# The end of the attention stage: who normalises the last tile, when the last sums are inverted, where one residual is added

## The edit

The last of the 64 tiles of probabilities (unit 15, second head, second half of the queries) is multiplied by its inverted sums on VectorE and not on GpSimd, with a semaphore of its own that TensorE waits for ahead of the last transposes. VectorE inverts the sums of unit 15's first head between the two low inputs, and not after both. The residual of sample 2 is added after the copy of the last transposed tile, and not before it.

```diff
-def low_inputs(nc, dve, shared, pair):
+def low_inputs(nc, dve, shared, pair, ahead_of_last=None):
...
     for c in range(CT):
+        if c == CT - 1 and ahead_of_last is not None:
+            ahead_of_last()
         dve.wait_ge(N1.diff_done, done + c + 1)
...
             for q in range(QT):
                 n = 2 * h + q
+                if g == UNITS - 1 and n == 2 * QT - 1:
+                    break
                 row = probs[:, g % PROBS, h, q, :]
                 nc.gpsimd.tensor_scalar(row, row, recip[:, s, n:n + 1], 1.0, ALU.mult, ALU.mult)\
                     .then_inc(norm_ready, 1)
...
                 if g == UNITS - 2:
-                    low_inputs(nc, dve, shared, 0)
-                for h in range(2) if g > 0 else (1,):
-                    invert_sums(g + 1, h)
+                    low_inputs(nc, dve, shared, 0, lambda: invert_sums(UNITS - 1, 0))
+                    invert_sums(UNITS - 1, 1)
+                else:
+                    for h in range(2) if g > 0 else (1,):
+                        invert_sums(g + 1, h)
             if 0 < m < B - 1 and v in (1, 2):
                 add_residual(m - 1, v - 1)
-            if g == UNITS - 1:
-                for part in range(2):
-                    add_residual(B - 2, part)
...
+        n = 2 * QT - 1
+        dve.wait_ge(recip_ready, 2 * UNITS)
+        last = probs[:, (UNITS - 1) % PROBS, 1, QT - 1, :]
+        nc.vector.tensor_scalar(last, last, recip[:, (UNITS - 1) % 2, n:n + 1], None, ALU.mult).then_inc(last_norm, 1)
         take_pT(UNITS - 1)
-        for part in range(2):
-            add_residual(B - 1, part)
+        for m in (B - 2, B - 1):
+            for part in range(2):
+                add_residual(m, part)
         dve.wait_ge(residual_added, B)
         norm1.moments(nc, dve, X, 1)
...
             for h in range(2):
-                pe.wait_ge(norm_ready, 4 * g + 2 * h + 2)
+                if g == UNITS - 1 and h == 1:
+                    pe.wait_ge(norm_ready, 4 * g + 2 * h + 1)
+                    pe.wait_ge(last_norm, 1)
+                else:
+                    pe.wait_ge(norm_ready, 4 * g + 2 * h + 2)
```

More of the change, by code:

```diff
@@ L340, in attention @@
     norm_ready = sem("norm_ready")
+    last_norm = sem("last_norm")
     turned_ready = sem("turned_ready")
```

## What the kernel has to compute

```python
att = jax.nn.softmax(jnp.einsum('nhqc,nhkc->nhqk', q * scale, k * scale), axis=-1)
y = jnp.einsum('nhqk,nhkc->nhqc', att, v)
out = jnp.einsum('co,nos->ncs', Wo, y) + bo[None, :, None]
x = input + out
...
xa = _ln(x, ln1_w, ln1_b)
sx = jnp.concatenate([state[:, i0 + 1][:, None], xa[:, :-1]], axis=1) - xa
xxx = xa + sx * maa_x
t = jnp.tanh(xxx @ maa_w1).reshape(B, L, 5, -1)
```

## Where the time went without the edit

| | before |
|---|---|
| median time, us (runs 120.59 to 123.49) | 120.59 |
| the profiled execution's time, us | 120.72 |
| its span on the slowest core, us | 118.9 |
| span over the eight cores, us | 118.3 to 118.9 |
| PE (TensorE matmul) busy, us | 106.3 |
| DVE (VectorE) busy, us | 88.0 |
| ACT (ScalarE) busy, us | 69.8 |
| POOL (GpSimd) busy, us | 48.0 |
| share of PE in the chain that ended last | 57% |
| share of DVE in it | 21% |

### One profiled run, no edit

How to read it: one execution, slowest core, us unless ns; L and a number is a source line. 1 busy time by engine, 2 the same in 40 slices (tenths; PEclk the granted TensorE clock), 3 DMA queues, 4 the chain that set the end, 5 groups by cost and what they waited for, 6 DMA issues and landing times.

```text
span 118.9 us, 2669 instructions; the slowest of 8 cores (118.3 to 118.9 us)
## 1 busy us (share of the span) xinstructions
PE 106.3 (89%) x936; PEld 70.8 (59%) x940; DVE 88.0 (74%) x213; ACT 69.8 (59%) x216; POOL 48.0 (40%) x103
## 2 busy tenths in 40 slices
PE   5998879999999899997997997989988999889990
PEld 2256646576765556555555753856857798644980
DVE  0345849687877668869769759899799999678852
ACT  4033579688988788867899856333443206524830
POOL 0000155084846653938676700004797795000000
PEclk9999999999999999999999999999999999999999
DMA  3965999700000000000000000000000000000002
GB/s 47 288 152 139 356 288 335 241 0 8 0 8 0 0 0 0 8 0 0 6 3 0 0 6 0 0 0 0 0 0 8 0 0 0 0 0 0 0 6 88
DMA packets 1981, 5.91 MB, mean 50 GB/s; under 512 B 432, under 2 KB 1584, under 8 KB 1840
## 3 DMA queue, kind: packets, MB, share of 16 engines
q1 hardware_dynamic: 1680, 5.40, 15.3%
q10 hardware_dynamic: 288, 0.33, 0.8%
HBM read 5.47 MB, written 0.26 MB: 48 GB/s over the span
## 4 chain that ended last, share of the span: by engine, by line
PE 57%; DVE 21%; ACT 8%; issue 7%; DMA 3%; POOL 2%; DVEq 0%; ACTq 0%
PE psum L690 10%; PE psum L730 8%; PE psum L143 6%; PE psum L710 5%; ACT probs L566 5%; DVE neg_max L453 4%; PE psum L670 3%; DMA X<-x_dram 3%; PE psum L1371 3%; PE psum L660 3%; DVE s L1049 3%; PE psum L1261 2%; DVE xj L971 2%; DVE a L1038 2%; PE psum L1442 2%
## 5 line engine op out<-in xcount | busy, mean ns | idle before, releaser
L387 POOL TENSOR_SCALAR probs<-probs,recip 128x256 f32<-128x256 f32 x64 | 29.6, 481 | 26.1 <-DVE recip L459 26.1
L566 ACT ACTIVATE probs<-psum,neg_max 128x256 f32<-128x256 f32 x64 | 29.7, 476 | 2.4 <-DVE neg_max L453 2.3
L453 DVE TENSOR_REDUCE neg_max<-psum 128x4 f32<-128x1024 f32 x16 | 19.5, 1219 | 2.2 <-PE psum L690 2.2
L730 PE MATMUL psum<-pT,z 128*64 128x256 f32 x128 | 17.2, 391 | 1.7 <-DVE pT L483 1.5
L690 PE MATMUL psum<-cd,qq 64*128 64x256 f32 x128 | 18.0, 397 | 0.4 <-ACT qq L575 0.2
L143 PE MATMUL psum<-idle 128*128 128x512 bf16 x42 | 12.7, 439 | 2.8 <-ACT probs L566 1.2
L730 PEld LDWEIGHTS psum<-pT,z 128*64 128x64 f32 x128 | 8.0, 136 | 9.9 <-issue 5.4
L945 POOL TENSOR_TENSOR rs<-r,s 128x256 f32<-128x256 f32 x15 | 11.5, 773 | 4.7 <-ACT r L1172 2.2
L566 ACT ACTIVATION_READ_ACCUMULATOR probs<-psum,neg_max 128x1 f32 x64 | 13.3, 207 | 0.0
L690 PEld LDWEIGHTS psum<-cd,qq 64*128 64x128 f32 x128 | 11.9, 186 | 2.1 <-issue 0.7
L710 PEld LDWEIGHTS psum<-ident,probs 64*128 64x128 f32 x256 | 9.4, 138 | 6.0 <-issue 5.8
(11 more groups left out here) (146 smaller groups left out, 167.9 us busy)
## 6 DMA issues: line engine op xcount, KB each, us to landing
params_sb<-params_dram SPq DMA_DIRECT2D x1, 3888.0 KB, 14.9
cd<-ctx_dram SPq DMA_DIRECT2D x2, 256.0 KB, 5.9
params_sb<-params_dram SPq DMA_DIRECT2D x1, 322.5 KB, 6.6
params_sb<-params_dram ACTq DMA_DIRECT2D x1, 260.0 KB, 4.4
X<-x_dram SPq DMA_DIRECT2D x1, 256.0 KB, 4.0
out_dram<-X SPq DMA_DIRECT2D x2, 128.0 KB, 1.9
params_sb<-params_dram ACTq DMA_DIRECT2D x1, 65.0 KB, 3.7
state_sb<-state_dram SPq DMA_DIRECT2D x1, 32.0 KB, 1.7
```

The costliest lines, as they stand in the source:

```text
L387: nc.gpsimd.tensor_scalar(row, row, recip[:, s, n:n + 1], 1.0, ALU.mult, ALU.mult)\
L453: nc.vector.tensor_reduce(neg_max[:, g % 2, :], both_scores(g), mybir.AxisListType.X, ALU.max, negate=True)\
L566: nc.scalar.activation(probs[:, g % PROBS, h, q, :], scores(g, h)[:, q * C:(q + 1) * C], ACT.Exp, bias=neg_max[:, s, n:n + 1], accum_out=s ...
L730: ins = nc.tensor.matmul(acc[m % 2][HALF[h]], z[:, m, k, 2 * v + h, :], pT[:, g % 2, h, k, :], start=v == 0 and k == 0, stop=v == HP - 1 a ...
```

## Measured

About level: a run takes 0.33% less time than it did.

The median went from 120.69 us (10 runs of before) to 120.36 us (10 runs of after); the ratio is 0.9967 with a 95% interval of 0.9956 to 0.9978, a gain of 0.27 to 0.53 us. In some executions of every kernel here one or more cores took over 2 us longer, most of them at a lower granted clock; the ratios leave these executions out (the medians of the others are 120.63 and 120.30 us), and as the profiled one of after was among them by its core 4, its core 2, which was not touched, is shown.

A forecast was written before the change was run, and what follows sets the result against it. The prediction took a relay between TensorE, VectorE and ScalarE in the last unit to bound the kernel. Its one term, -0.23 us for TensorE's wait for GpSimd, led to 120.35 us, range 119.95 to 120.75 us.

The forecast's parts named there:

- a relay from engine to engine: End of attention, last unit: TensorE, VectorE and ScalarE follow one another; a gain at the head arrives nearly in full.
- the wait of the second half of the transposes for GpSimd: Last unit's transposes on TensorE: only their second half waited, 0.23 us for the fourth tile; this wait goes.
- the end of the low products: TensorE, last unit: the first transposes cannot start before it, at 66.90 us; the rest of GpSimd's 0.75 us stays hidden.
- The term of the sum: Last unit's transposes: the removed wait for GpSimd's fourth tile, -0.23 us or 0.2%, was the whole sum.
- ScalarE's table load: Ahead of the last copy: over at 67.64 us, it would hold back more than a copy start near 67.65 us.
- The moved residual: VectorE after the last copy: its 0.47 + 0.42 us fits into the 1.27 us that VectorE idled.
- the earlier inversion and the tile on VectorE: Last unit: GpSimd's three remaining tiles done by 66.6 us, VectorE's by 66.9, both before the second half's start near 67.2.
- The fear that the inversion between the low inputs would delay the low products: Slower case: low products delayed 0.15 us, moved residual overrunning as much, no wait recovered, about 120.9 us; no separate chance given.

## Looking back

### Why the prediction was right, and what it sized too small

The main cause is that TensorE no longer stands still between the two halves of the last sixteen transposes: they took 1.02 us before and 0.72 after, and the start of the last residual, counted from the low products, moved from 4.22 to 3.91 us. The kernel gained 0.33 us between medians, 0.27 to 0.53 by the interval.

- The prediction read the end of attention as a relay from engine to engine, in which what is gained at the head arrives at the end nearly in full. It held: 0.31 us won in the stage, 0.27 us found at the end as a mean over the cores, 0.33 us in the time.
- It named the wait of the second half of the transposes for GpSimd as the only time to be won, and the end of the low products as the bound behind it. Both held: in the profile after, the sixteen transposes follow the low products in one row, and the chain that ended last no longer passes through GpSimd. In three kernels that had the last tile ready 1.09, 1.36 or 1.40 us after the low products began the stage was the same to 0.01 us, so making the tile still earlier brought nothing.
- The term of the sum was a little small: 0.23 us against 0.30. The 0.23 us was the idle time recorded ahead of the second half's weight loads. By the single instructions of the traces the matmuls lost more: the ninth of the sixteen transposes began 0.56 us after the first in before (66.84 to 67.40 us) and 0.30 us in after (66.18 to 66.48), and the half behind the stop took 0.46 us against 0.42: its second pair began 0.11 us after its first, the later pairs 0.06 apart. The stop costs what the whole group takes longer, and this could be read ahead: the sixteen transposes of the unit before the last, which had all their tiles, took 0.73 us in the kernel before, those of the last unit 1.02, a difference of 0.29 us. With the residual put back ahead of the tile on VectorE the recorded wait was 0.39 us, and the stage was 0.60 us longer than in the kernel after, so there too the idle time alone was too small a price.
- The prediction was wrong that ScalarE's table load "would hold back more than that". The load did hold ScalarE's half of the last copy, which takes the transposed tiles out of PSUM: the load ended at 65.70 + 1.28 = 66.98 us on core 2, and the copy started at 66.99, 0.06 us after VectorE's half. But TensorE needs both halves, and ScalarE's takes 0.59 us, VectorE's 0.69: they ended at 67.58 and 67.62 us, so VectorE's decided, and 0.31 us arrived. The prediction compared the starts, where the ends count.
- The moved residual was said to fit into VectorE's idle time. It did: 0.42 us of 1.27 were left, and with that move alone the kernel took 0.9996 of the time of before (0.9983 to 1.0010). It brings nothing by itself but is the condition for the tile on VectorE: with the tile there and the residual left ahead of it, the tile was ready 1.90 us after the low products instead of 1.71, and the kernel was slower than before, at 1.0029 (1.0008 to 1.0050).
- The prediction put the earlier inversion and the tile on VectorE into one step and did not ask whether one of them would do. Either is enough in the stage: with the inversion alone and all four tiles on GpSimd the last residual started 3.92 us after the low products, with the tile on VectorE and the inversion in its old place 3.91. For the time itself these two are not settled: the first has a ratio of 0.9965 with an interval from 0.9914 to 1.0015, the second a single run of 120.32 us.
- The fear that the inversion between the low inputs would delay the low products did not come true. In the profile after, the delayed low input was done at 64.18 + 0.49 = 64.67 us, 0.31 us before the low products began; these still waited for TensorE, which was busy with the transposes of the unit before until then.
- That the measured 120.36 us lies 0.01 us from the forecast of 120.35 is luck. The forecast was counted from 120.59, the median of three runs of before; ten runs gave 120.69. A base 0.10 us too low and a gain 0.10 us too small cancelled.

### What to carry to other kernels

When an engine stops in the middle of a group of like instructions, price the stop by the length of that group against one that ran through, and then look for what binds next: here it was TensorE's own order of work, and a tile ready at 1.09 us brought no more than one at 1.40. Before work is moved to another engine, see whether the wait of the slow engine can be shortened by order alone; moving a 0.15 us inversion ahead of one instruction did in this stage what moving a tile did. And see what the engine that takes over a piece of work has queued ahead of it: behind two residual additions the tile arrived later on VectorE (1.90 us) than it had on the slower GpSimd (1.71).

### What the runs showed of the hardware

- VectorE and GpSimd normalising at the same time slowed each other little. With the inversion in its old place, VectorE's tile (66.81 to 67.18 us, core 1) fell on GpSimd's third tile, which took 0.58 us instead of the 0.48 of its first two; VectorE's took 0.372 us, against 0.338 where GpSimd had no tile left. In the kernel after (core 2), VectorE's tile began at 65.70 us, while GpSimd's last one ran (65.45 to 65.93), and that one took 0.48 us. The Trainium skill's page "SBUF — State Buffer", section "Who interferes with whom", says that the two share a port pair as an exclusive lock, that a `tensor_scalar` of VectorE can take it in its two-port modes, and that the loser then fully blocks. By estimate a full block of the third tile until VectorE was done would have ended it at about 67.18 + 0.48 = 67.66 us; it ended at 67.45. So the trace does not show a full block here; which mode the instruction ran in, no run shows.
- TensorE started 0.14 us after VectorE had finished the last tile when that was what it waited for (67.06 + 0.35 to 67.55, by the chain), but 0.04 us after GpSimd had finished it in the kernel before (67.35 to 67.40). In the first case two waits stand ahead of the instruction, in the second one. Two also stand ahead of the last unit's product with the transposed tiles, which began 0.15 us after VectorE's copy in every profile here. Whether the second wait is the reason was not tried.
